# Projections on row halves of the array, and the low halves of the up-projection made by ACT and POOL

### Which function is being tuned?

```python
def _L0_xattn_ref(Q, K, V, Wq, bq, Wk, bk, Wv, bv, gamma):
    q = jnp.einsum('oc,bcn->bon', Wq, Q) + bq[None, :, None]
    k = jnp.einsum('oc,bcn->bon', Wk, K) + bk[None, :, None]
    v = jnp.einsum('oc,bcn->bon', Wv, V) + bv[None, :, None]
    energy = jnp.einsum('bcn,bcm->bnm', q, k)
    attention = jax.nn.softmax(energy, axis=-1)
    out = jnp.einsum('bcm,bnm->bcn', v, attention)
    return gamma * out + V

def _L0_ffn_ref(x, c1_w, c2_w, w1, w2t):
    inter = xf @ c1_w.T @ c2_w.T                      # xf: 2048 x 512, inter: 2048 x 1792
    idx = argmax over each block of 32 of the 1792, one index a block
    h = relu(w1[idx] . xf);  out = h . w2t[idx]

x = x + tanh(g_xattn) * _L0_xattn_ref(_layernorm(x), ctx, ctx, ...)
x = x + tanh(g_ffn) * _L0_ffn_ref(_layernorm(x), ...)
```

### What was edited?

It has two parts and a new order. In the projections both halves now lie in the partitions of their own batch: ACT and POOL each make one instruction of 128 partitions where there were two of 64; q and k are projected by six matmuls of 64 contraction rows, alternating between the upper and the lower rows of the array and between two PSUM banks, where there were four of 128 rows; v by three matmuls of 128 rows where there were four. From the second tile on, ACT writes the clipped up-projection a second time in full precision into a slot of `stage` (four slots), POOL subtracts the high half, and the bank is free after ACT's two reads; DVE's `h_low` stays for the first tile alone. All tables of beats are new, so the order on each engine changes throughout.

```diff
 def bank_free(eng, g):
-            if i < NV:
-                eng.wait_ge(s_h, NV * t + i + 1)
+            if i < NV and t == 0:
+                eng.wait_ge(s_h, i + 1)
+            elif i < NV:
+                eng.wait_ge(s_hhi, NV * t + i + 1)
+                eng.wait_ge(s_hf, NV * (t - 1) + i + 1)
...
 POOL
 def ctx_low(p):            # xn_low(p) alike, with xn, xs
-                for b in range(2):
-                    hi, lo = halves(b)
-                    eng.wait_ge(s_chi, 2 * p + b + 1)
-                    eng.tensor_tensor(cs[lo, b, :], ct[hi, j, :], cs[hi, b, :].bitcast(F32), ALU.subtract).then_inc(s_clo, 1)
+                eng.wait_ge(s_chi, p + 1)
+                eng.tensor_tensor(cs[:, 1, :], ct[:, j, :], cs[:, 0, :].bitcast(F32), ALU.subtract).then_inc(s_clo, 1)
...
+            def h_low(t, v):
+                if t:
+                    n = NV * (t - 1) + v
+                    eng.wait_ge(s_hhi, NV * t + v + 1)
+                    eng.wait_ge(s_hf, n + 1)
+                    eng.tensor_tensor(hl[:, 2 * v:2 * v + 2, :], stage[:, n % HF, :].rearrange("p (s k) -> p s k", s=2),
+                                      hh[:, 2 * v:2 * v + 2, :], ALU.subtract).then_inc(s_h, 1)
+                    eng.wait_ge(s_h, NV + n + 1)
...
 ACT
 def ctx_high(p):           # xn_high(p) alike, with xn, xs
-                for b in range(2):
-                    hi, _ = halves(b)
-                    act(cs[hi, b, :], ct[hi, j, :], ACT.Copy).then_inc(s_chi, 1)
+                act(cs[:, 0, :], ct[:, j, :], ACT.Copy).then_inc(s_chi, 1)
...
+            def relu_full(t, v):
+                if t:
+                    n = NV * (t - 1) + v
+                    eng.wait_ge(s_hps, NV * t + v + 1)
+                    if n >= HF:
+                        eng.wait_ge(s_h, NV + n - HF + 1)
...
+                    act(stage[:, n % HF, :], up_bank(t, v)[:, :], ACT.Relu).then_inc(s_hf, 1)
...
 DVE
 def h_low(t, v):
+                if t:
+                    return
...
 PE
+            def project(o, wh, wl, v):
+                for k, (w, half_of) in enumerate(((wh, 0), (wh, 1), (wl, 0))):
+                    for b in range(2):
+                        part = slice(b * C, (b + 1) * C)
+                        last = mm(o[:, b, :], w[part, :], v[part, half_of, :], start=(k == 0), stop=(k == 2))
+                return last
 def proj_q(p):             # proj_k(p) alike
-                for b in range(2):
-                    mm(o[:, b, :], wqh[:, :], xs[:, b, :], start=True, stop=False)
-                    last = mm(o[:, b, :], wql[:, b, :], xs[:, b, :], start=False, stop=True)
-                last.then_inc(s_qps, 1)
+                project(bank(7 * p), wqh, wql, xs).then_inc(s_qps, 1)
 def proj_v(p):
-                for b in range(2):
-                    mm(o, wvh[:, b, :], cs[:, b, :], start=(b == 0), stop=False)
-                    last = mm(o, wvl[:, b, :], cs[:, b, :], start=False, stop=(b == 1))
-                last.then_inc(s_vps, 1)
+                mm(o, wvh[:, :], cs[:, 0, :], start=True, stop=False)
+                mm(o, wvh[:, :], cs[:, 1, :], start=False, stop=False)
+                mm(o, wvl[:, :], cs[:, 0, :], start=False, stop=True).then_inc(s_vps, 1)
```

More of the change, by code:

```diff
@@ L41 @@
 TSLOTS = 3
+HF = 4
 RES = 6
[L45 to L100, removed]
@@ new lines @@
+PAIR_FIRST = [(-229.21, "ctx_high"), (-225.14, "ctx_low"), (-206.81, "load"), (-174.94, "power"), (-174.58, "xn"),
+              (-165.2, "xn_high"), (-117.13, "stats"), (-109.93, "proj_k"), (-108.96, "stats_sum"),
+              (-108.52, "xn_low"), (-72.76, "k_high"), (-71.88, "proj_q"), (-65.77, "z_ctx"), (-58.38, "q_high"),
+              (-58.18, "z_add"), (-56.93, "k_low"), (-39.68, "q_low"), (-28.63, "energy", 0), (-19.42, "proj_v"),
+              (-7.8, "energy_max", 0), (-4.12, "v_scale"), (-3.61, "energy_exp", 0), (6.61, "v_high"),
+              (7.59, "p_high", 0), (7.86, "v_low"), (9.7, "energy", 1), (16.29, "p_low", 0),
+              (16.38, "turn_high", 0), (20.51, "energy", 2), (30.05, "energy_max", 1), (30.35, "energy_exp", 1),
+              (31.25, "energy_max", 2), (33.34, "energy", 3), (34.6, "turn_low", 0), (36.17, "energy_exp", 2),
+              (36.55, "p_high", 1), (36.83, "p_high", 2), (38.76, "p_low", 1), (42.43, "turn_high", 1),
+              (44.19, "energy_max", 3), (46.21, "p_low", 2), (47.36, "energy_exp", 3), (50.19, "recip"),
+              (50.41, "p_high", 3), (51.22, "turn_high", 2), (53.32, "turn_low", 1), (53.51, "recip_out"),
+              (56.81, "res_power"), (57.8, "p_low", 3), (57.85, "turn_high", 3), (58.52, "turn_v"),
+              (58.84, "turn_low", 2), (61.23, "turn_low", 3), (61.47, "recip_in"), (61.81, "weigh_high"),
+              (63.34, "weigh_low"), (63.57, "normed"), (64.96, "residual"), (65.02, "res_stats"), (65.31, "y"),
+              (65.37, "res_sum"), (68.37, "y_high"), (71.85, "y_low"), (72.86, "turn_x2"), (80.07, "rank"),
+              (80.52, "rank_split"), (83.43, "mask", 0), (84.94, "pick", 0), (85.48, "mask", 1),
+              (89.19, "pick", 1), (94.6, "mask", 2), (98.62, "pick", 2), (98.76, "mask", 3), (102.24, "pick", 3),
+              (117.78, "turn_mask")]
@@ new lines @@
+PAIR_SECOND = [(-71.28, "stats"), (-68.18, "load"), (-43.18, "z_ctx"), (-25.73, "stats_sum"), (-25.68, "ctx_high"),
+               (-24.65, "ctx_low"), (-20.64, "power"), (-20.28, "xn"), (-19.99, "xn_high"), (-12.14, "xn_low"),
+               (-10.6, "proj_q"), (-6.44, "z_add"), (-5.37, "q_high"), (-1.08, "q_low"), (-0.83, "proj_k"),
+               (0.97, "proj_v"), (2.91, "k_high"), (10.53, "v_scale"), (10.64, "v_high"), (11.34, "k_low"),
+               (11.36, "v_low"), (12.03, "energy", 0), (12.32, "energy_max", 0), (12.34, "energy_exp", 0),
+               (13.87, "p_high", 0), (15.48, "energy", 1), (15.76, "energy_max", 1), (16.14, "energy_exp", 1),
+               (16.19, "energy", 2), (16.31, "p_high", 1), (16.45, "turn_high", 0), (17.56, "energy", 3),
+               (18.15, "turn_v"), (18.96, "energy_max", 2), (19.46, "turn_high", 1), (20.39, "p_low", 0),
+               (20.66, "turn_low", 0), (20.66, "p_low", 1), (21.25, "turn_low", 1), (21.94, "energy_max", 3),
+               (22.89, "energy_exp", 2), (23.94, "p_high", 2), (24.08, "energy_exp", 3), (29.32, "p_high", 3),
+               (29.46, "recip"), (29.74, "p_low", 2), (30.2, "p_low", 3), (31.73, "turn_high", 2),
+               (34.62, "turn_low", 2), (39.21, "recip_out"), (40.31, "turn_high", 3), (41.13, "turn_low", 3),
+               (41.52, "weigh_high"), (41.54, "recip_in"), (42.86, "weigh_low"), (42.98, "normed"),
+               (43.29, "residual"), (45.99, "res_power"), (46.67, "res_stats"), (48.23, "y"), (48.33, "res_sum"),
+               (48.59, "y_high"), (50.7, "y_low"), (51.25, "turn_x2"), (53.66, "rank"), (56.54, "rank_split"),
+               (57.4, "mask", 0), (59.07, "pick", 0), (61.34, "mask", 1), (64.95, "pick", 1), (65.88, "mask", 2),
+               (67.39, "pick", 2), (67.85, "mask", 3), (69.41, "pick", 3), (73.24, "turn_mask")]
@@ new lines @@
+PAIR_ITEMS = [(-22.91, "load"), (-20.75, "ctx_high"), (-19.25, "ctx_low"), (-16.99, "stats"),
+              (-14.58, "stats_sum"), (-10.3, "power"), (-8.52, "xn"), (-8.16, "xn_high"), (-5.08, "xn_low"),
+              (-3.63, "proj_q"), (-1.65, "z_ctx"), (-1.2, "q_high"), (-0.74, "z_add"), (-0.12, "proj_k"),
+              (-0, "k_high"), (1.18, "q_low"), (2.28, "k_low"), (3.02, "proj_v"), (3.24, "energy", 0),
+              (4.99, "v_scale"), (5.85, "v_high"), (6.5, "energy_max", 0), (7.93, "energy_exp", 0),
+              (7.98, "v_low"), (9.63, "turn_v"), (9.64, "p_high", 0), (10.29, "energy", 1),
+              (11.83, "turn_high", 0), (12.05, "energy", 2), (12.56, "energy_max", 1), (13.63, "p_low", 0),
+              (14.74, "energy_exp", 1), (14.78, "energy_max", 2), (15.92, "p_high", 1), (16.62, "turn_low", 0),
+              (16.67, "energy", 3), (17.69, "energy_exp", 2), (18.96, "p_low", 1), (19.33, "turn_high", 1),
+              (19.5, "energy_max", 3), (19.68, "p_high", 2), (20.68, "p_low", 2), (22.72, "turn_high", 2),
+              (23.16, "energy_exp", 3), (23.96, "turn_low", 1), (24.64, "turn_low", 2), (25.51, "recip"),
+              (26.24, "p_high", 3), (26.84, "turn_high", 3), (26.89, "recip_out"), (29.06, "p_low", 3),
+              (31.99, "weigh_high"), (34.37, "turn_low", 3), (34.75, "weigh_low"), (36.06, "recip_in"),
+              (36.83, "normed"), (38.03, "residual"), (39.5, "res_stats"), (40.55, "res_power"),
+              (40.77, "res_sum"), (43.51, "y"), (43.56, "y_high"), (43.77, "y_low"), (47.23, "turn_x2"),
+              (50.73, "rank"), (51.01, "rank_split"), (52.81, "mask", 0), (53.7, "pick", 0), (55.78, "mask", 1),
+              (58.51, "pick", 1), (59.65, "mask", 2), (60.53, "pick", 2), (62.69, "mask", 3), (63.93, "pick", 3),
+              (67.89, "turn_mask")]
@@ new lines @@
```

(130 more changed lines are left out.)

98 lines of the change are left out of this document (14 added, 84 removed), and 94 rows, old and new, of tables (TILE_FIRST, TILE_ITEMS, TILE_LAST, WEIGHT_ITEMS).

### What did one profiled run look like?

One profiled execution on the slowest core, in us unless ns is written; L12 is line 12 of the kernel. 1 busy time (PEld: TensorE's weight loads), 2 busy tenths in 40 slices (PEclk: granted clock), 3 DMA queues, 4 the chain that ended last, 5 costly groups with the idle time before them and its releaser, 6 DMA issues.

```text
span 574.7 us, 9242 instructions
## 1 busy us (share of the span) xinstructions
PE 477.7 (83%) x3092; PEld 305.7 (53%) x3092; DVE 469.6 (82%) x712; ACT 340.3 (59%) x584; POOL 198.1 (34%) x181
## 2 busy tenths in 40 slices
PE   1220442647999999999999999999999999999997
PEld 0110221324864586558655864586558645864863
DVE  3999889888999999899989899999898989864211
ACT  3554567494949494949494949494949393720110
POOL 4221318785616160616061506150615070010000
PEclk9999985758999999999999999999999999999999
DMA  7499998978677686758575867685769474841101
GB/s 253 112 203 200 248 226 202 185 142 157 125 139 128 146 156 120 137 135 140 136 141 132 141 133 140 134 147 127 145 129 170 105 141 96 137 101 45 29 0 38
DMA packets 220096, 79.34 MB, mean 138 GB/s; under 512 B 205584, under 2 KB 206224, under 8 KB 220048
## 3 DMA queue, kind: packets, MB, share of 16 engines
q1 hardware_dynamic: 220048, 78.75, 67.1%
HBM read 25.17 MB, written 4.26 MB: 51 GB/s over the span
## 4 chain that ended last, share of the span: by engine, by line
PE 66%; DMA 3%; DVE 3%; issue 1%; SPq 1%; POOL 0%; DVEq 0%; POOLq 0%
PE psF L1088 8%; PE psF L1090 7%; PE psF L1089 7%; PE psF L1104 7%; PE psF L1106 7%; PE psF L1105 7%; PE psA L1035 4%; PE ring L1018 3%; DMA x<-yh 3%; PE psM L1070 2%; PE psA L1045 2%; PE psF L1085 2%; DVE ph L840 1%; PE ring L985 1%; PE ring L1005 1%
## 5 line engine op out<-in xcount | busy, mean ns | idle before, releaser
L1088 PE MATMUL psF<-x,w1s 128*128 128x256 f16 x448 | 122.4, 273 | 0.0
L1090 PE MATMUL psF<-x,w1s 128*128 128x256 f16 x448 | 122.1, 273 | 0.0
L1089 PE MATMUL psF<-x,w1s 128*128 128x256 f16 x448 | 122.1, 273 | 0.0
L662 ACT ACTIVATE pe<-ring,nmax 128x512 f32<-128x512 f32 x128 | 86.4, 680 | 24.2 <-DVE nmax L830 22.9
L840 DVE SCALAR_TENSOR_TENSOR ph<-pe,ph 128x1024 f16<-128x1024 f32 x64 | 87.3, 1363 | 1.6 <-ACT ph L673 1.3
L1104 PE MATMUL psF<-w2h,hh 128*128 128x512 f16 x224 | 85.4, 381 | 0.0
L1105 PE MATMUL psF<-w2h,hl 128*128 128x512 f16 x224 | 84.9, 379 | 0.0
L1106 PE MATMUL psF<-w2l,hh 128*128 128x512 f16 x224 | 84.9, 379 | 0.0
L1018 PE MATMUL ring<-ks,qs 128*128 128x512 f32 x128 | 48.0, 474 | 43.4 <-ACT pe L662 23.9
L830 DVE TENSOR_REDUCE nmax<-ring 128x2 f32<-128x1024 f32 x64 | 77.8, 1217 | 7.7 <-PE ring L1018 7.5
L561 POOL TENSOR_TENSOR rrstd<-rrstd,half 128x1 f32<-128x1 f32 x16 | 9.2, 577 | 187.2 <-DVE rrstd L872 187.2
(11 more groups left out here) (113 smaller groups left out, 910.8 us busy)
## 6 DMA issues: line engine op xcount, KB each, us to landing
stage<-in_w SPq DMA_DIRECT2D x42, 256.0 KB, 3.3
ct<-in_ctx SPq DMA_DIRECT2D x16, 256.0 KB, 3.7
xt<-in_x SPq DMA_DIRECT2D x16, 256.0 KB, 3.7
rows<-spare SPq DMA_DIRECT2D x32, 128.0 KB, 3.0
out<-res SPq DMA_DIRECT2D x16, 256.0 KB, 3.1
pt<-ph SPq DMA_TRANSPOSE x128, 3.3
hl<-in_c SPq DMA_DIRECT2D x1, 896.0 KB, 5.0
hh<-in_c SPq DMA_DIRECT2D x1, 256.0 KB, 5.5
```

What stands on the lines that cost most here:

```text
L662: act(pe[:, n % ESLOTS, k, :], bank(7 * p + 3 + i)[:, k, :], ACT.Exp, bias=nmax[:, n % 4, k:k + 1], accum_out=ssum[:, p % 4, col:col + 1]) ...
L1088: mm(o, w1s[:, 0, c, cols], xh, start=False, stop=False)
L1089: mm(o, w1s[:, 1, c, cols], xh, start=False, stop=False)
L1090: last = mm(o, w1s[:, 0, c, cols], xl, start=False, stop=(c == NC - 1))
```

### How long did it take before?

| | us |
|---|---|
| median of 3 runs | 579.02 (576.74 to 579.44) |
| the profiled execution's own time | 576.5 |
| its span in the trace | 574.7 |
| PE busy | 477.7 (83%) |
| DVE busy | 469.6 (82%) |
| ACT busy | 340.3 (59%) |
| POOL busy | 198.1 (34%) |
| 16 DMA engines, queue 1 | 67.1% of the span |

### What was predicted before the run?

The prediction took PE as the bound from about 165 us, DVE before; 577 to 579 us less 11 (projections 8 to 9, start 2 to 3, low halves next to nothing) gave about 567 us, range 556 to 579.

### What happened to the run time?

Run time went up by 0.86%.

The changed kernel takes 582.51 us (median of 19 runs), the kernel before 577.23 us in the same series: ratio 1.0086, 95% interval 1.0068 to 1.0104, so slower by 0.9%. The profiled execution took 584.3 us, with a span of 582.5 us where the kernel before had 574.7.

What follows compares the result with a forecast made beforehand.

Steps and rivals of the forecast that it cites:

- PE sets the pace from about 165 us on: From about 165 us to the end PE bounds the kernel, busy 59.51 of 60 us; before that DVE does.
- moving the low halves from DVE to ACT and POOL earns next to nothing: Steady part: DVE sheds 4.8 us a tile, POOL rises to near 30 of 60 us, PE waits for neither.
- The step on the projections: q, k, v on PE: overlapping row halves and one v matmul less save about 0.63 us a pair, 8 to 9 us.
- The gain at the start: Chain to the first projections: less POOL and ACT work saves 2 to 3 us, most of it hidden behind DVE.
- a milder: Milder way to a slower kernel: new order or POOL's slower h_low makes PE wait; unpriced, within the 0.14 for slower.

### Why was the prediction wrong?

The prediction was 567 us, faster by 1.8%; the kernel got slower, 577.23 to 582.51 us. The main cause is the new order of work: with both parts of the change in the old order, and one POOL instruction moved out of the way, the kernel takes 573.22 us. Set against the kernel before in the series of each, the new order turns a gain of 3.7 us into a loss of 5.3, so it costs 9.0 us.

- That PE sets the pace from about 165 us on held. With both parts in the old order it was busy 297.14 of the 300 us from 180 to 480, in the changed kernel 291.41. The spans of these two traces are 10.8 us apart (571.7 and 582.5). Of this PE stands idle 5.7 us longer from 180 to 480 us and 2.8 us longer behind it; before 180 us it is idle for as long in both (86.6 us). The other 2.4 us are a longer busy time, with a granted clock of 0.86 in the first 180 us where the old order has 0.88.
- That moving the low halves from DVE to ACT and POOL earns next to nothing held: with and without it, in the old order, 573.22 and 573.24 us. In the middle of the changed kernel DVE was busy 50.18 of 60 us in place of 54.46 and PE did not notice, for PE was not waiting for DVE. POOL ended at 24.30 of 60 us, less than the 30 forecast, as its subtraction took 1.18 us and not 1.75.
- The step on the projections, the largest term of the forecast, failed in its size: "six take 0.72 us in place of 0.92", which with one matmul less for v was to save 0.63 us a pair. The row halves overlap as the column halves do, their pairs starting 0.004 us apart, but the prediction priced only the matmuls and not the change of tiling around them. PE gives a q or k projection about 1.0 us, from the matmul ahead to the one behind (308.72 to 309.94 us, less the 0.22 us of the one ahead), where six at 0.12 are 0.70: entering and leaving cost about 0.3 us. Before, four full matmuls took 0.93 to 1.03 us in the same count. Over the pairs between 180 and 480 us of the traces of the kernel before and of the projections alone, in the old order, q went from 0.93 to 0.99 us on average, k from 0.97 to 1.01 and v, with three matmuls in place of four, from 1.11 to 0.88. That saves 0.13 us a pair, under 2 us in 13 or 14 pairs, where 8 to 9 had been forecast. The Trainium skill's page "TensorE: Matmul & The Clock Gate", section "Measured speedup vs the span model", has packed matmuls last as long as one plus about 4 ns for each further one. The trace agrees on the 0.004 us between starts; the 0.3 us around a group come on top here.
- The gain at the start, taken as 2 to 3 us and mostly hidden behind DVE, was the larger one. The projections alone measured 3.4 us. One matmul of v in each of 16 pairs would be 3.7 us, but that these agree is chance: PE's busy time hardly changed (477.7 and 477.4 us), while its idle time before 180 us fell from 91.2 to 86.7. In all five traces with the new projections it is 86.6 to 86.7 us, in all three with the old ones over 90, whatever the order of work.
- The cost of changing the tiling stood in the trace of the kernel before. There the attention's 16 column-half matmuls start two at a time, every 0.216 us, which makes 1.73 us; the next matmul started 1.85 us after the first of them (306.00 to 307.85), and that first came 0.33 us after the full matmul ahead, where 0.23 is the pace. So this group, too, paid about 0.1 us on entering and 0.1 on leaving.
- The step that failed outright was to take the order as neutral. The new tables of beats were named as "a milder" way to the other side, without a price, and put at nothing in the sum. Their measured price is the largest term of all, 9.0 us against 3.4 for the projections and nothing for the low halves.

Where the new order loses can be read off PE. `rank` needs the normalised residual of its pair, which goes from `weigh_low` through DVE, POOL, ACT, POOL again and a transposing transfer. From 235 us to 475 us PE had 14.4 to 15.1 us of its own work between the two in the old order; in the new order it had 13.9 to 14.1 in one pair and 11.4 in the next (its busy time there). One such place in the changed kernel, timeline of PE (start us, us, line, tile; in brackets the idle time ahead and its releaser):

```profile
471.60 0.38 PE L1113 MATMUL psF<-w2l,hh 128*128 128x512 f16 x1
472.94 0.23 PE L1064 MATMUL psM<-x,c1h 128*128 128x128 f16 x1 [0.95 <-DMA x<-yh]
```

The work in front ran out 1 us before the transfer landed. Such waits are 5.3 us in all; with those of the mask (3.5 us), of the last tile but one (1.9 us) and smaller ones PE waited 12.2 us after 165 us, against 3.6 us in the old order.

In the last tile but one the loss is of another kind. POOL and ACT walk their lists in order, and the new lists have work of the last pair, which waits for its attention, in front of work of this tile that was ready. On POOL that is `res_power` (its `rrstd`), with five `h_low` behind it; on ACT it is `y`, in front of a `relu` whose matmuls were done. ACT's and then POOL's timeline in the changed kernel:

```profile
517.21 0.81 ACT L684 ACTIVATE y<-res,rrstd 128x512 f32<-128x512 f32 x1 [8.64 <-POOL rrstd L563]
517.93 0.57 ACT L718 ACTIVATE hh<-psF 128x512 f16<-128x512 f32 x1
518.50 0.60 ACT L714 ACTIVATE stage<-psF 128x512 f32<-128x512 f32 x1
```

```profile
516.27 0.55 POOL L561 TENSOR_TENSOR rrstd<-rrstd,half 128x1 f32<-128x1 f32 x1 [18.17 <-DVE rrstd L879]
...
517.26 6.08 POOL L577 TENSOR_TENSOR hl<-stage,hh 128x512 f16<-128x512 f32 x5
```

PE waited 1.9 us here, until 519.20. The profile puts that down to the `hh` of 517.93, but PE's bank is free only after the `stage` write behind it, which ended at 519.10. That write needed the slot that POOL's first `h_low` gave back at 518.41, so it would hardly have come sooner without `y` in ACT's way: the fault in POOL's list was enough. The old order has the same fault on POOL, where it cost 7.2 us when h_low was moved there with both parts in (580.43 us, and 573.22 with `res_power` moved back). The Trainium skill says on its page "PSUM — Partial Sum Buffer", section "Engine vs sequencer instructions", that the queues of ScalarE, VectorE and GpSimdE are strictly first in, first out. The traces agree: with the low halves alone in the old order a subtraction of POOL that was ready was held for 19 us behind an instruction that waited.

What stays open: which of the new beats make up the 9.0 us was not settled one by one. Moving `rank` later in the new order, with the last pair's `y` and `res_power`, took the wait for `x<-yh` from 5.3 to 1.4 us but brought one of 11.0 us for the mask's input, and the kernel got 5 us slower. Nor was the new order timed on the old code, so its price without the two parts is not known; with the low halves alone, projections as before, it was 12.3 us more than the old order (598.63 against 586.37 us).

### What carries over to other kernels?

When a change brings a new order of the work, price the order as a term of its own: put the same code in the old order and time it. On the engine that sets the pace, compare for each result the length of the chain that makes it with the work that stands between, pair by pair and not on average. When work moves to another engine's in-order queue, look for the instruction in that queue that waits longest, above all where the pipeline runs out at the end; here a single beat was worth 7.2 us. And before a small gain is given a cause, see in the trace in which stage it arises: the 3.4 us of the projections agree with one saved matmul a pair, and came from the start.
